# A conditioned transformer block on one core: order of the transfers, loads and statistics around the seam between batches

**Profile.** How to read it: one execution, slowest core, us unless ns; L and a number is a source line. 1 busy time by engine, 2 the same in 40 slices (tenths; PEclk the granted TensorE clock), 3 DMA queues, 4 the chain that set the end, 5 groups by cost and what they waited for, 6 DMA issues and landing times.

```text
span 485.3 us, 8976 instructions
## 1 busy us (share of the span) xinstructions
PE 430.5 (89%) x3365; PEld 305.4 (63%) x3365; DVE 333.6 (69%) x647; ACT 258.3 (53%) x426; POOL 137.6 (28%) x163
## 2 busy tenths in 40 slices
PE   1986488889999997899999997999999997987996
PEld 0455014456699883466699873467799863555996
DVE  3896687776578876775678875866688884545631
ACT  1121015777745355687745365696744365776553
POOL 1456012222311623231311614132302524001143
PEclk9997657999999999899999998999999998999999
DMA  8975640101356004101554005002553012000000
GB/s 236 245 241 168 154 116 13 51 1 34 100 159 152 1 27 110 40 2 34 140 147 122 2 27 147 2 2 65 155 144 80 3 57 67 3 3 1 1 24 26
DMA packets 35904, 37.66 MB, mean 78 GB/s; under 512 B 4602, under 2 KB 34001, under 8 KB 35861
## 3 DMA queue, kind: packets, MB, share of 16 engines
q1 hardware_dynamic: 35861, 37.08, 28.2%
HBM read 27.37 MB, written 9.45 MB: 76 GB/s over the span
## 4 chain that ended last, share of the span: by engine, by line
PE 59%; DVE 18%; DMA 7%; SPq 6%; issue 5%; POOL 2%; ACT 2%; POOLq 0%; DVEq 0%; ACTq 0%
PE B L688 10%; PE Cb L481 8%; PE A L435 8%; PE B L465 7%; DVE mx L1009 5%; PE A L369 5%; SPq L231 3%; PE Db L665 3%; PE Cb L665 3%; DMA QS<-mr 2%; PE Db L669 2%; PE Cb L669 2%; DMA out<-x 1%; PE B L543 1%; DMA Pr<-in_w_ada 1%
## 5 line engine op out<-in xcount | busy, mean ns | idle before, releaser
L1009 DVE TENSOR_REDUCE mx<-A 128x1 f32<-128x512 f32 x212 | 137.3, 687 | 42.3 <-PE A L435 42.2
L799 ACT ACTIVATE Pr<-B 128x1024 f32<-128x1024 f32 x128 | 128.1, 1022 | 69.4 <-PE B L465 68.8
L465 PE MATMUL B<-QS,KS 111*128 111x256 bf16 x512 | 78.7, 279 | 11.3 <-DMA QS<-mr 10.0
L435 PE MATMUL A<-KS,QS 108*128 108x512 bf16 x212 | 82.3, 395 | 6.2 <-DVE mx L1009 3.8
L465 PEld LDWEIGHTS B<-QS,KS 111*128 111x128 bf16 x512 | 47.0, 99 | 40.4 <-issue 12.1
L481 PE MATMUL Cb<-Pr,V 128*32 128x256 f32 x1024 | 71.0, 396 | 0.0
L688 PE MATMUL B<-W2H,oH 128*128 128x288 f32 x144 | 53.7, 373 | 0.2 <-POOL oL L1333 0.2
L481 PEld LDWEIGHTS Cb<-Pr,V 128*32 128x32 f32 x1024 | 27.3, 111 | 27.0 <-issue 12.8
L1288 POOL TENSOR_TENSOR qk<-FQ,qk 126x512 bf16<-126x512 f32 (+1 forms) x20 | 25.9, 1297 | 60.0 <-DVE qk L1002 56.8
L688 PE MATMUL B<-W2H,oL 128*128 128x288 f32 x144 | 42.5, 295 | 0.0
L688 PE MATMUL B<-W2L,oH 128*128 128x288 f32 x144 | 42.4, 295 | 0.0
(11 more groups left out here) (208 smaller groups left out, 895.6 us busy)
## 6 DMA issues: line engine op xcount, KB each, us to landing
QS<-qk_scratch SPq DMA_DIRECT2D x96, 72.0 KB
KS<-qk_scratch SPq DMA_DIRECT2D x96, 72.0 KB
qk_scratch<-qk SPq DMA_DIRECT2D x16, 378.0 KB
xs<-in_x SPq DMA_DIRECT2D x4, 576.0 KB, 3.9
x<-in_x SPq DMA_DIRECT2D x4, 576.0 KB, 4.6
out<-x SPq DMA_DIRECT2D x8, 288.0 KB, 2.2
QS<-mr SPq DMA_DIRECT2D x96, 2.0 KB
Pr<-in_w_ada SPq DMA_DIRECT2D x6, 216.0 KB, 5.5
```

Of the source, the lines that this page charges most:

```text
L435: pe.matmul((A[n % 2] if bank is None else bank)[:, :], QS[0:QROWS, h, qb * P:(qb + 1) * P], KS[0:QROWS, h, :], start=True, stop=True).the ...
L465: i = pe.matmul(BB[u % 2][:, j // 2, half_of(j % 2)], KS[0:MROW + 3, g * G + j, kb * P:(kb + 1) * P], QS[0:MROW + 3, g * G + j, half_of(p ...
L799: act.activation(Pr[:, u % 4, :, :], BB[u % 2][:, :, :], ACT.Exp, scale=SCALE).then_inc(ex, 1)
L1009: dve.tensor_reduce(mx[:, g % 2, column(n):column(n) + 1], (A[n % 2] if bank is None else bank)[:, :], AX, ALU.max, negate=True).then_inc( ...
```

**Timings so far.**

| | us |
|---|---|
| median of 3 runs (lowest, highest) | 489.67 (487.43, 490.96) |
| the profiled execution, its own time | 487.09 |
| its span in the profile | 485.3 |
| PE busy | 430.5 (89%) |
| DVE busy | 333.6 (69%) |
| ACT busy | 258.3 (53%) |
| POOL busy | 137.6 (28%) |

**Task.**

```python
ada = silu(c) @ W_ada + b_ada
shift_msa, scale_msa, gate_msa, shift_mlp, scale_mlp, gate_mlp = jnp.split(ada, 6, axis=-1)
h = layernorm(x) * (1 + scale_msa) + shift_msa
x = x + gate_msa * attention(h, W_qkv, b_qkv, W_proj, b_proj)   # softmax(q k^T / sqrt(18)) v, projected
h = layernorm(x) * (1 + scale_mlp) + shift_mlp
x = x + gate_mlp * (gelu(h @ W_fc1 + b_fc1) @ W_fc2 + b_fc2)
```

**Modification.**

- `mrow` sends the rows part by part (`j` outside, `q` inside), the first part once `m0` says that ScalarE has written it, each later part once GpSimd has.
- In the queue's `body`, the second half of the last batch's result is stored, and `x1` loaded, behind `mrow(b, 1)`; the gate is loaded at the seam's start. The load of the next but one x into `xs` stands behind the stacks of the next batch; batch 1's is loaded before the loop.
- On VectorE, `add_scaled(b - 1, 1)` moves from unit (0, 3) to (0, 6). The statistics of x for batch b + 2 are taken in steps 13 to 16 of the MLP of batch b, and aggregated behind `add_mlp(b, 1)`; those of batch 1 in phase 0 of batch 0. The normalization of the next x moves from (2, 0) to (1, 6) and (1, 7), its copied rest staying at (2, 0). `add_mlp` works tile by tile.
- On GpSimd, the sum into `x1` moves behind `max_rest(b, 2)`, the inverse deviation ahead of it, and `add_bias` of the second half one step ahead. The late maxima are shifted by a unit or two.

The declarations of the new semaphores `f2t` and `ydt` are left out.

```diff
@@ -177,7 +177,7 @@
 
         EARLY = 4
         LATE = [(g, n) for g in (2, 3) for n in range(EARLY if g == 2 else 0, N1)]
-        LATE_IN_UNIT = [2, 1, 1, 2, 2, 2, 1, 1] + [2, 2, 2, 2, 1, 1, 2, 2] + [1, 1]
+        LATE_IN_UNIT = [2, 1, 1, 2, 2, 2, 1, 1] + [2, 2, 2, 2, 1, 2, 1, 1] + [2, 1]
         LATE_AT = [LATE[sum(LATE_IN_UNIT[:u]):sum(LATE_IN_UNIT[:u + 1])] for u in range(NG * U)]
         assert sum(LATE_IN_UNIT) == len(LATE)
 
...
@@ -223,11 +223,14 @@
 
         def mrow(sp, b, p):
 
-            sp.wait_ge(mstep, 3 * (NG * b + p + 1))
-            h0 = p % 2 * 2 * G
-            for q in range(HT):
-                t0 = (p // 2 * HT + q) * P
-                for j in range(3):
+            i, h0 = NG * b + p, p % 2 * 2 * G
+            for j in range(3):
+                if j == 0:
+                    sp.wait_ge(m0, i + 1)
+                else:
+                    sp.wait_ge(mstep, 3 * i + j + 1)
+                for q in range(HT):
+                    t0 = (p // 2 * HT + q) * P
                     sp.dma_start(QS[MROW + j:MROW + j + 1, h0:h0 + 2 * G, t0:t0 + P],
                                  mr[q * 2 * G:(q + 1) * 2 * G, p % 2, j, :]).then_inc(d_mrow[p % 2], 16)
 
...
@@ -283,28 +286,38 @@
                 sp.dma_start(QS[i * D:(i + 1) * D, hs, :], part(j, q0)).then_inc(d_stk[g], 16)
                 sp.dma_start(KS[i * D:(i + 1) * D, hs, :], part(k, k0)).then_inc(d_stk[g], 16)
 
+        def load_xs(sp, b):
+
+            sp.wait_ge(t1, 3 * b)
+            if b > 1:
+                sp.wait_ge(t2, 4 * (b - 1))
+            sp.wait_ge(v_init, 1)
+            sp.dma_start(xs[:, :, 0:C], x[b].rearrange("(t p) c -> p t c", p=P)).then_inc(d_x, 16)
+
+        def store(sp, b, q):
+            sp.wait_ge(yt, 2 * b + q + 1)
+            sp.wait_ge(v_init, 1)
+            sp.dma_start(out[b, q * 2 * P:(q + 1) * 2 * P, :].rearrange("(t p) c -> p t c", p=P),
+                         x1[:, 2 * q:2 * q + 2, :]).then_inc(d_out, 16)
+
         def body(sp, b, more):
             mrow(sp, b, 1)
-            if more:
-                sp.wait_ge(yd, 2 * b + 1)
-                sp.wait_ge(t1, 3 * b + 3)
-                sp.wait_ge(v_init, 1)
-                sp.dma_start(xs[:, :, 0:C], x[b + 1].rearrange("(t p) c -> p t c", p=P)).then_inc(d_x, 16)
+            if b > 0:
+                store(sp, b - 1, 1)
+                sp.wait_ge(d_out, 16 * 2 * b)
+                load_x1(sp, b)
             for g in (2, 3):
                 mrow(sp, b, g)
             if more:
                 front(sp, b + 1)
+            if b + 2 < B:
+                load_xs(sp, b + 2)
+            if more:
                 mrow(sp, b + 1, 0)
-            for i in range(2):
-                sp.wait_ge(yt, 2 * b + i + 1)
-                sp.wait_ge(v_init, 1)
-                sp.dma_start(out[b, i * 2 * P:(i + 1) * 2 * P, :].rearrange("(t p) c -> p t c", p=P),
-                             x1[:, 2 * i:2 * i + 2, :]).then_inc(d_out, 16)
+            store(sp, b, 0)
             if more:
+                sp.wait_ge(yd, 2 * b + 4)
                 load_gate(sp, b + 1)
-                sp.wait_ge(d_out, 16 * 2 * (b + 1))
-                sp.wait_ge(v_init, 1)
-                load_x1(sp, b + 1)
 
         @block.sync
         def _(sp):
...
@@ -355,9 +368,11 @@
             load_gate(sp, 0)
             mrow(sp, 0, 0)
             load_x1(sp, 0)
+            load_xs(sp, 1)
             for b in range(B - 1):
                 body(sp, b, True)
             body(sp, B - 1, False)
+            store(sp, B - 1, 1)
             sp.wait_ge(d_out, 16 * 2 * B)
 
 
...
@@ -689,6 +704,8 @@
                               start=(m == 0 and j == 0), stop=(m == FM - 1 and j == 2))
             if t == 1:
                 i.then_inc(f2, 1)
+            elif m == FM - 1:
+                i.then_inc(f2t, 1)
 
         @block.tensor
         def _(pe):
...
@@ -940,17 +957,23 @@
             nc.vector.wait_ge(ln2s, TT * b + HT * (q + 1))
             aggregate_tiles(ln2a, 10 * b + 5 * q, ln2v, tiles_of(q))
 
-        def normed(b, w, src, ready, done, ts, count):
+        def normed_tiles(b, w, src, ready, done, ts, count):
 
             nc.vector.wait_ge(ready, count)
-            n = ts.stop - ts.start
             for t in range(ts.start, ts.stop):
                 nc.vector.tensor_scalar(xs[:, t, 0:C], src[:, t, 0:C], mean[:, t:t + 1], rs[:, w, t:t + 1],
                                         ALU.subtract, ALU.mult).then_inc(done, 1)
+
+        def repeat_rest(b, w, done, ts):
+
+            n = ts.stop - ts.start
             nc.vector.wait_ge(done, TT * b + ts.stop)
-
             nc.vector.tensor_copy(xs[:, ts, C:3 * P].rearrange("p t (a c) -> p t a c", c=REM),
                                   xs[:, ts, KC * P:C].unsqueeze(2).to_broadcast([P, n, 3, REM])).then_inc(xnr[w], 1)
+
+        def normed(b, w, src, ready, done, ts, count):
+            normed_tiles(b, w, src, ready, done, ts, count)
+            repeat_rest(b, w, done, ts)
 
         def split_h(b, c):
             dve = nc.vector
...
@@ -1067,15 +1090,19 @@
         def add_mlp(b, q):
 
             dve = nc.vector
-            dve.wait_ge(f2, STEPS * b + FM * (q + 1))
             if 2 * b + q > 0:
                 dve.wait_ge(yt, 2 * b + q)
-            dve.tensor_tensor(tmp[:, :, :], BB[q][:, :, 0:C], gate[:, 1, :].unsqueeze(1).to_broadcast([P, HT, C]),
-                              ALU.mult).then_inc(yd, 1)
+            for t in range(HT):
+                if t == 0:
+                    dve.wait_ge(f2t, 2 * b + q + 1)
+                else:
+                    dve.wait_ge(f2, STEPS * b + FM * (q + 1))
+                dve.tensor_tensor(tmp[:, t, :], BB[q][:, t, 0:C], gate[:, 1, :], ALU.mult).then_inc((ydt, yd)[t], 1)
 
         def add_scaled(b, q):
 
             dve = nc.vector
+            dve.wait_ge(ydt, 2 * b + q + 1)
             dve.wait_ge(yd, 2 * b + q + 3)
             dve.wait_ge(g_x2, 2 * b + q + 1)
             dve.tensor_tensor(x1[:, tiles_of(q), :], x1[:, tiles_of(q), :], tmp[:, :, :], ALU.add).then_inc(yt, 1)
...
@@ -1093,16 +1120,18 @@
                 for u in range(U):
                     for h, n in LATE_AT[p * U + u]:
                         maximum(b, h, n, late_bank(h, n))
-                    if b > 0 and (p, u) == (0, 3):
+                    if b > 0 and (p, u) == (0, 6):
                         add_scaled(b - 1, 1)
+                    if b == 0 and (p, u) in ((0, 6), (0, 7)):
+                        dve.wait_ge(d_x, 16 * 2)
+                        for t in range(u % 2 * HT, u % 2 * HT + HT):
+                            stats(1, t, xs, ln1s)
+                    if b == 0 and (p, u) == (1, 2):
+                        aggregate_first(1)
+                    if more and (p, u) in ((1, 6), (1, 7)):
+                        normed_tiles(b + 1, 0, xs, g_rs1, xn1, tiles_of(u % 2), b + 2)
                     if more and (p, u) == (2, 0):
-                        normed(b + 1, 0, xs, g_rs1, xn1, slice(0, TT), b + 2)
-                    if more and (p, u) == (1, 4):
-                        dve.wait_ge(d_x, 16 * (b + 2))
-                        for t in range(TT):
-                            stats(b + 1, t, xs, ln1s)
-                    if more and (p, u) == (1, 5):
-                        aggregate_first(b + 1)
+                        repeat_rest(b + 1, 0, xn1, slice(0, TT))
                     if more and (p, u) == (2, 3):
                         split_h(b + 1, 0)
                         dve.wait_ge(t1, 3 * b + 5)
...
@@ -1156,7 +1185,12 @@
                     add_mlp(b, 0)
                 if k == FM + 3:
                     add_scaled(b, 0)
+                if b + 2 < B and FM + 4 <= k < FM + 4 + TT:
+                    dve.wait_ge(d_x, 16 * (b + 3))
+                    stats(b + 2, k - FM - 4, xs, ln1s)
             add_mlp(b, 1)
+            if b + 2 < B:
+                aggregate_first(b + 2)
             if not more:
                 add_scaled(b, 1)
 
...
@@ -1303,15 +1337,15 @@
             gp = nc.gpsimd
             max_rest(b, 1)
             gp.wait_ge(d_gate, 16 * (b + 1))
-            if isinstance(b, int) is False or b == 0:
+            if b == 0:
                 gp.wait_ge(v_bp, 1)
             gp.tensor_tensor(gb[:, :, :], gate[:, :, :], biasB[:, 0:2, :], ALU.mult).then_inc(g_gb, 1)
+            if more:
+                inverse_std(0, ln1v, b + 2, g_rs1, slice(0, TT))
+            max_rest(b, 2)
             gp.wait_ge(g_gb, b + 1)
             gp.wait_ge(d_x1, 16 * (b + 1))
             gp.tensor_tensor(x1[:, :, :], x1[:, :, :], gb[:, 0, :].unsqueeze(1).to_broadcast([P, TT, C]), ALU.add).then_inc(g_x1, 1)
-            max_rest(b, 2)
-            if more:
-                inverse_std(0, ln1v, b + 2, g_rs1, slice(0, TT))
             max_rest(b, 3)
             if more:
                 low_h(b + 1)
...
@@ -1332,8 +1366,8 @@
                 gp.wait_ge(f2, STEPS * b + k - NG + 1)
```

(12 more changed lines are left out.)

**Predicted.** TensorE was taken to bound the kernel, standing still mainly at the seam between batches. 10 + 3 + 1 - 1.5 us, cut by 2 us, gave 10.5 us less: 479.2 us, range 475 to 485.

**Effect.** Run time went down by 3.8%.

The changed kernel takes 470.46 us (median of 4 runs, 469.6 to 471.4) against 489.33 us before (4 runs): 18.9 us less, a ratio of 0.9616 with a 95% interval of 0.9576 to 0.9656. The profiled execution of the changed kernel took 471.40 us, its span is 469.6 us. The two profiled executions differ by 15.7 us only, because the one of before was 2.2 us under its median and this one 0.9 us over its own.

What follows compares the result with a forecast made beforehand.

Steps and rivals of the forecast that it cites:

- 10 us of waits for the rows: TensorE's five waits for rows of negated maxima, about 2.7, 2.7, 2.4, 1.2 and 1.0 us, go: 10 us.
- 3 us of clock behind them: Value matmuls after the idle stretch: 0.9 us or somewhat more comes back at three seams, about 3 us.
- 1 us for the statistics: Next x's statistics leave the attention stage, where VectorE held TensorE a little: perhaps 1 us gained in all.
- 1.5 us for their aggregation at the seam: Aggregation of the statistics at two seams, ahead of the next maxima on VectorE: about 0.7 us each, 1.5 us lost.
- 2 us for new small waits: Gain cut by 2 us for new small waits behind the old ones.
- The way to the other side: Seam maxima pushed late, row wait stays, MLP's second half stalls on VectorE: 1.5 us more per batch, 495 us; slower 0.03.

Runs made afterwards that it cites:

- the order undone: Changed kernel with store and x1 load ahead of the rows of phase 1 again and add_scaled back at unit (0, 3): 481.64 us.
- the order alone: Kernel before with store and x1 load behind the rows of phase 1, each row's sends still held for its last part: 482.44 us.

**Why the prediction was right or wrong.**

The prediction was 479.2 us, 475 to 485; measured were 470.46 us. The direction and the main mechanism were right; the gain was forecast at 10.5 us and is 18.9 us. The forecast was a sum: 10 us of waits for the rows, 3 us of clock behind them, 1 us for the statistics, less 1.5 us for their aggregation at the seam and 2 us for new small waits.

**The main cause is the wait for the rows of the maxima, and it was read rightly.** Before, TensorE stood idle 10.0 us in five waits for six small DMAs that the queue held back behind a store and the load that waits for it. In the changed kernel there is no such wait. Putting the store and the load ahead of the rows again (with the residual sum back at unit (0, 3)) cost 11.2 us and brought back three waits of 2.67, 2.30 and 2.31 us. The two changes to the queue alone, store and load behind the rows and the rows sent part by part, took 12.8 of the 18.9 us off the kernel before. Both are needed: store and load moved alone, with the sends still held for the last part, took off 6.5 us; holding the sends again in the changed kernel cost 5.7 us. The forecast's list of the five waits (2.7, 2.7, 2.4, 1.2, 1.0 us) is off in two; they were 2.74, 2.44, 2.38, 1.43 and 1.02 us. Their sum of 10.0 us is right.

**The lower clock behind the wait was seen and sized too small.** The prediction took 0.9 us or somewhat more at each of three seams, 3 us, from one group of matmuls that took 1.87 instead of 1.00 us. The granted clock in steps of 2 us, second batch of the kernel before (columns: PE busy, clock, DMA share, GB/s):

```profile
193.00:195.00 2.00, 1.80 (x12) 0.96 0.80 228
195.00:197.00 2.00, 2.00 (x18) 0.50 0.21 72
197.00:199.00 2.00, 2.00 (x13) 0.69 0.00 0
199.00:201.00 2.00, 1.91 (x22) 1.00 0.00 0
```

The fall lasts longer than that one group: the shares missing here, 0.04, 0.50 and 0.31 of 2 us, make 1.7 us. Nor did TensorE leave the idle stretch at the lower clock, as the forecast has it: the scores that ended the wait at 193.07 us took 0.61 us, as they did before it, and the clock fell 1.8 us later, with TensorE busy again. Measured over the stretch, less the waits and the statistics' share, it is 1.8, 1.5 and 1.5 us in the three batches, 4.8 us in all: 1.8 us more than forecast. 0.50 is 1.2 GHz and 1.00 is 2.4 GHz. The Trainium skill, TensorE: Matmul & The Clock Gate, Part 1 (The HAM clock gate), lists two states of the gate, 2.4 GHz when TensorE is busy and 1.2 GHz when it is idle. On the levels this trace agrees: in steps of 0.25 us it shows 1.00 up to 194.75 us and 0.50 from 195.00 to 198.00 us, and values between them are steps that hold both. On the moment it does not quite: the lower level came only after the idle stretch had ended.

**The statistics were the term that was most wrong.** The step that failed is "VectorE held TensorE a little: perhaps 1 us in all", with 1.5 us set against it for the aggregation, a net loss of 0.5 us. The load, the statistics and the normalization of the next x, moved alone in the kernel before, took 3.7 us off (2.6 to 5.7 us by the interval of the ratio). At full clock, in the first batch, the stretch that held them (from the maxima's transpose in phase 1 to the next, in phase 2) went from 15.58 to 13.83 us in the changed kernel, 1.75 us (1.55 us with that part moved alone), and this happens in three batches: 5.3 us. Two stalls of TensorE make most of it, 0.90 us behind the four statistics and 0.58 us behind the four normalizations, both put down in the waits to the maxima behind them. They were in the trace of before, three times each; the prediction did not price them stall by stall. Of the 5.3 us, 0.44 us at each of two seams and about 0.36 us in each of three stretches behind phase 2's transpose are given back in the changed kernel, 2.0 us. The price of the aggregation was right: 0.7 us at each of two seams was forecast, and with the statistics moved alone the seam's start grew by 0.69 us there. In the changed kernel the smaller changes take 0.24 us back at each seam, which leaves 0.44 us.

**The 2 us held back for new small waits did not come.** Behind the old wait TensorE had work: from 180 to 205 us in the changed kernel, around the second batch's seam, it waits 0.3 us for the maxima, and 0.6 us that the profile puts down to no other engine.

So 10.5 us, plus 1.8 us of clock, plus 3.8 us of statistics (a gain of 3.3 us where a loss of 0.5 us was forecast), plus the 2 us held back, is 18.1 us; the missing 0.8 us is within what the smaller changes (up to about 2 us) and the spread of the runs can hold.

**The way to the other side** (moved statistics and gate load push the seam's maxima and stall the MLP) did not happen: the seam's start grew by 0.44 us, and the MLP with its four added statistics took as long as without them (second batch, first matmul to last: 40.77 us before, 40.78 us changed).

**What the traces alone understate.** The last batch's row wait of 1.43 us went, yet that batch's end took 58.76 us against 58.72 us, because the clock was low for longer behind the last idle stretch. With store and load put ahead of the rows again the same end took 56.15 us with the clock at 1.00 throughout. Such falls come and go between executions: the mean granted clock in the four executions of that kernel was 0.944, 0.936, 0.948 and 0.936. So the 15.7 us between two profiled executions is no measure; the medians are. The profiled execution of the kernel before had a clock of 0.950, where its 14 executions beside the experiments had 0.933 to 0.947; the changed kernel had 0.953 in the profiled execution and 0.956 in the other three. Times the spans, the missing clock comes to about 28 us and 21 us, an estimate from these means: over many executions up to 7 us of the gain may be clock, and not 4.8 us. The estimate is on the high side, because a low clock costs nothing while TensorE is idle.

**What to carry to other kernels.**

In an in-order DMA queue, look at what stands between the moment a small transfer's data is there and its issue: a store, and a load that waits for the store to land, cost this kernel a wait on its busiest engine in every batch, and sending the small transfer in the pieces in which it is made was worth another 6.3 us on top of the 6.5 us of moving it. Look too at what stands ahead of the pieces on the engine that makes them: when the load came later, GpSimd's sum into `x1` waited for it and made the next rows late. Price such a wait with the clock that falls behind it, from the whole stretch at the lower clock and not from one group of instructions. And when work leaves the engine that feeds the critical one, add up the short stalls behind it over all iterations, and look for them by what stands in the queue ahead of the releaser, since the wait is booked on the instruction after it.

**What the runs showed of the hardware that was not expected.**

- The granted clock fell after most waits of 2.3 to 2.7 us at a seam, but not all: after 7 of 10 row waits of 2.30 to 2.74 us. It fell after all three in the kernel before (2.74, 2.44, 2.38 us), after 2.74 and 2.40 us but not after 2.38 us with the statistics moved alone, after 2.67 and 2.30 us but not after 2.31 us with the order undone, and not after one of 2.39 us with the order alone.
- In these seven cases the clock fell only when TensorE was at work again, 0.2 to 1.9 us after the wait had ended.
- It fell once without a long wait, 1.3 us behind stalls of 0.79 and 0.90 us with one matmul group between them; stalls of 0.18 and 0.90 us in the next batch of the same kernel left it up.
- Each fall at a seam of the kernel before had a missing share of 1.7 us. Three of them, 4.8 us as measured over the stretches, were a quarter of the gain.
